# A written-out order for the attention part of a fused layer: which turn of a unit does the row maxima, the transposes and the values

## The chip, the cores and the metric

The kernel runs on one core of one Trainium2 chip. The metric is the time on the device in microseconds (us) for one execution of the whole program, the median over several runs. Three runs of the kernel before gave 925.94 us (median), between 924.27 and 928.21 us. The execution that the profiler recorded took 924.12 us, and its span from the first to the last instruction is 922.2 us.

## The reference, cut to what matters

x has 4 batches of 1024 rows of 128 numbers. One layer is computed: a layernorm with a scale and a shift from a small conditioning input, causal attention with 16 heads of 8 numbers and a rotary embedding, a gated residual, a second layernorm, and a mixture of 8 experts with the two best weighted. The change touches the attention alone:

```
scores = jnp.einsum('bnqh,bnkh->bnqk', q, k) / scale
causal = jnp.tril(jnp.ones((l, l), bool))
scores = jnp.where(causal, scores, jnp.finfo(scores.dtype).min)
attn = jax.nn.softmax(scores, axis=-1)
ctx = jnp.einsum('bnqk,bnkh->bnqh', attn, v)
...
y = jnp.einsum('tei,ehi->teh', jax.nn.silu(h1) * h3, w2)
out = jnp.einsum('te,teh->th', expert_w, y)
```

## The kernel before

The program has three parts. First come the norms, the projections and the rotary embedding, and the splitting of q and k into a rounded and a rest part, written to scratch in memory. Then comes the attention, and then the expert part, in a loop over 8 chunks of 512 rows. Only the attention is changed.

Attention is done in 16 **units**. A unit is 4 heads of one batch, all 1024 rows. Its q and k lie in one of three buffers, loaded by 8 DMAs (`load_unit`, L335 on), which wait until the unit three before has given its last values (`units_done`). For one unit five kinds of work are done:

- **Pieces.** The softmax needs the row maxima before the exponentials. A piece (`max_piece`, L991) computes scores with the queries on the partitions into a pair of banks of PSUM (L1008), adds the causal mask by small matmuls where it is a diagonal piece (L1014), and VectorE reduces the pair to negated maxima (L787, `reduce_piece`). A unit has 20 pieces: numbers 0 to 5 for the first 512 queries, 6 to 19 for the others. They go through two pairs of banks in turn, `bank_of`: what comes at place p waits until VectorE has emptied place p - 2 (`emptied`).
- **Turns of the maxima**, N0 and N1. After the last piece of a half, VectorE joins and splits the maxima (`split_neg`, L795 to L800), TensorE transposes them (`turn_neg`, L1022), VectorE copies them out (`read_neg`, L808) and SyncE sends them by 4 DMAs (L353) into rows of q. The scores of that half wait for these DMAs (`neg_loaded`).
- **Scores.** `score` (L1066) computes keys by queries in 12 **key steps** q0 to q11 with 512 or fewer columns, in pairs of banks out of a ring of three. ScalarE takes the exponential of each of the two banks of a pair (an **item**, L607). A new pair waits until the first item of the pair before it is done (`score_banks_free`). GpSimd masks the diagonal blocks (L453).
- **Values.** `weigh_values` (L1044) multiplies the exponentials of one key step with v, two key steps behind the scores.
- **Turns of the context**, T0 and T1. ScalarE copies each half of the result out (`evacuate_context`, L615), TensorE transposes it in 4 matmuls (`turn_context`, L1029) and VectorE divides by the sums (L815, L817).

Pieces, N0, N1, T0 and T1 share the two pairs of banks, so VectorE and TensorE do them in the same order.

TensorE's order is one loop over key steps with 4 **slots** each, 48 slots in a unit. In slot 0 and, in key steps with 4 items, in slot 2 it issues a pair of scores of the key step two ahead of the values. In slot 1 it issues the values. At the end of each slot come the pieces and turns that `FILLS` has there. Slot numbers below count from the values of key step 0, so that slot 0 begins with the scores of key step 2. `vector_banks` works `FILLS` out by a rule. It spreads the pieces of the next unit, in the order of their numbers, over the slots by their estimated cost, 12 slots (`EARLY`) ahead of time. N0 of a unit stands ahead of its piece 9, N1 ahead of piece 3 of the unit after, T0 in slot 18 and T1 in slot 2 of the next unit. Everything of unit 0 and the early pieces of unit 1 stand in a prologue ahead of the first scores (slot -1). The last unit has no pieces beside it.

Of the kernel before, what the change touches and what calls it, by code (L numbers as in the profile page):

```python
# [30 lines left out]
CH = 512  # L31
NCH = B * L // CH
NB = L // P
CB = CH // P
G = 4
UNITS = B * NH // G
# [19 lines left out]
def key_steps():  # L56

    out = []
    for c in range(2):
        for kb in range(CB * (c + 1)):  # L60
            out.append((c, kb, max(0, kb - CB * c) * P))
    return out


KEYS = key_steps()
NQ = len(KEYS)
# [3 lines left out]
def score_items():  # L70

    out, begin = [], []
    for q, (_, _, off) in enumerate(KEYS):
        begin.append(len(out))
        out += [(q, hs) for hs in (((0, 1), (2, 3)) if 2 * (CH - off) <= CH else ((0,), (2,), (1,), (3,)))]
    return out, begin + [len(out)]


ITEMS, FIRST_ITEM = score_items()
NI = len(ITEMS)  # L80
SLOTS = G * NQ
VALUES_SLOT = 1
CTX_AT = [CB * G + 2, SLOTS + 2]


def max_pieces():

    def of(qb, c0, w, part):
        banks = [((0, 1), (2, 3))] if 2 * w <= CH else [((0,), (2,)), ((1,), (3,))]
        return [(b, qb, c0, w, part) for b in banks]  # L90

    out = []
    for qb in range(CB):
        out += of(qb, 0, (qb + 1) * P, 2)
    first = len(out)
    for qb in range(CB, NB):
        out += of(qb, CH, (qb - CB + 1) * P, 1) + of(qb, 0, CH, 0)
    return out, first


PIECES, FIRST_CHUNK_PIECES = max_pieces()
NP = len(PIECES)
NEG0_AT = FIRST_CHUNK_PIECES + 3
NEG1_AT = 3
EARLY = 3 * G
PIECE, NEG, CTX = "piece", "neg", "ctx"


def vector_banks():

    step = [(CH - KEYS[(q + 2) % NQ][2]) * G for q in range(NQ)]
    time = [(step[n // G] + 200 * (FIRST_ITEM[n // G + 1] - FIRST_ITEM[n // G])) / G for n in range(SLOTS)]
    cost = [150 + 2 * w * len(banks[0]) for banks, _, _, w, _ in PIECES]
    fills, place = {}, {}

    def fill(slot, kind, unit, which):
        place[kind, unit, which] = len(place)  # L120
        fills.setdefault(slot, []).append((kind, unit, which))

    def piece(slot, v, m):
        if m == NEG0_AT:
            fill(slot, NEG, v, 0)
        if m == NEG1_AT and v:
            fill(slot, NEG, v - 1, 1)
        fill(slot, PIECE, v, m)

    for m in range(NP):  # L130
        piece(-1, 0, m)
    begins = [(v, m, v + sum(cost[:m]) / sum(cost) - sum(time[SLOTS - EARLY:]) / sum(time))
              for v in range(1, UNITS) for m in range(NP)]
    i = 0
    while begins[i][2] < 1:
        piece(-1, *begins[i][:2])
        i += 1
    for s in range(SLOTS * UNITS):
        u, n = divmod(s, SLOTS)
        now = u + 1 + sum(time[:n + 1]) / sum(time)  # L140
        while i < len(begins) and begins[i][2] < now:
            piece(s, *begins[i][:2])
            i += 1
        if s == SLOTS * (UNITS - 1) - G:
            fill(s, NEG, UNITS - 1, 1)
        for c in range(2):
            if s >= CTX_AT[c] and (s - CTX_AT[c]) % SLOTS == 0:
                fill(s, CTX, (s - CTX_AT[c]) // SLOTS, c)
    fill(SLOTS * UNITS, CTX, UNITS - 1, 1)
    assert i == len(begins) and len(place) == UNITS * (NP + 4)  # L150
    return fills, place


FILLS, PLACE = vector_banks()


def build(nc, x, w_in5, cols_in, wo, wgT, w1T, w3T, w2T, cT, wmod,
# [6 lines left out]
    with ExitStack() as ctx:  # L164
# [3 lines left out]
        def sem(name):  # L168
            return ctx.enter_context(nc.semaphore(name))
# [90 lines left out]
        S = {n: sem(n) for n in names}  # L260
# [263 lines left out]
        def _(act):  # L524
# [75 lines left out]
            def exp(u, n):  # L600

                q, heads = ITEMS[n]
                off, at = KEYS[q][2], NI * u + n
                act.wait_ge(S["scores_ready"], at + 1)
                if n == FIRST_ITEM[q] and NQ * u + q >= BUFS:
                    act.wait_ge(S["probs_given_back"], NQ * u + q + 1 - BUFS)
                nc.scalar.activation(probs[:, q % BUFS, heads[0]:heads[-1] + 1, off:],  # L607
                                     ps[:, at % SCORE_RING, 0:len(heads) * (CH - off)].rearrange("p (h w) -> p h w", h=len(heads)),
                                     ACT.Exp, scale=float(HD) ** -0.5).then_inc(S["score_banks_free"], 1)

            def evacuate_context(u, c):
                act.wait_ge(S["probs_given_back"], NQ * u + (CB, NQ)[c])
                if u:
                    act.wait_ge(S["filled"], PLACE[CTX, u - 1, c] + 1)
                nc.scalar.activation(cat[:, c, :], ps[:, B_CTX, :], ACT.Copy).then_inc(S["ctx_evac"], 1)  # L615

            for u in range(UNITS):
                for n in range(NI):
                    exp(u, n)
                    if n == FIRST_ITEM[1] + 2 and u:  # L620
                        evacuate_context(u - 1, 1)
                    if n == FIRST_ITEM[CB + 1] + 2:
                        evacuate_context(u, 0)
            evacuate_context(UNITS - 1, 1)

# [80 lines left out]
        def _(dve):  # L706
# [8 lines left out]
            n = 1  # L715
# [73 lines left out]
            def split_neg(v, c):  # L789

                dst = neg_split[:, c]
                src = neg[:, 2]
                dve.wait_ge(S["emptied"], PLACE[PIECE, v, NP - 1 if c else FIRST_CHUNK_PIECES - 1] + 1)
                if c:
                    nc.vector.tensor_tensor(negm[:], neg[:, 0], neg[:, 1], ALU.min).then_inc(S["neg_min"], 1)  # L795
                    dve.wait_ge(S["neg_min"], v + 1)
                    src = negm[:]
                nc.vector.tensor_copy(dst[:, :, 0, :], src).then_inc(S["neg_hi"], 1)
                dve.wait_ge(S["neg_hi"], 2 * v + (c + 1))
                nc.vector.tensor_tensor(dst[:, :, 1, :], src, dst[:, :, 0, :].bitcast(F32), ALU.subtract  # L800
                                        ).then_inc(S["neg_lo"], 1)
# [21 lines left out]
            for slot in range(-1, SLOTS * UNITS + 1):  # L823
                for kind, u, which in FILLS.get(slot, ()):
                    if kind == PIECE:
                        reduce_piece(u, which)
                        if which in (FIRST_CHUNK_PIECES - 1, NP - 1):
                            split_neg(u, int(which == NP - 1))
                    elif kind == NEG:
                        read_neg(u, which)  # L830
                    else:
                        finish_context(u, which)
# [105 lines left out]
        def _(pe):  # L938
# [56 lines left out]
            def max_piece(v, m):  # L995

                banks, qb, c0, w, part = PIECES[m]
                k = v % BUFS
                if m == 0:
                    pe.wait_ge(qk_loaded[k], 16 * UNIT_DMAS * (v // BUFS + 1))  # L1000
                bank = bank_of(PLACE[PIECE, v, m])
                heads, first = len(banks[0]), banks[0][0]

                def rows(n):
                    return slice(PAIR * n, PAIR * (n + 1))

                for n in range(2):
                    last = mm(ps[:, bank + n, 0:heads * w], q_s[k][rows(n), qb * P:(qb + 1) * P],  # L1008
                              k_s[k][rows(n), first:first + heads, c0:c0 + w], start=True, stop=True)
                if part:  # L1010
                    for part_rows, keys in enumerate((P, PAIR)):
                        for n in range(2):
                            half, dst = rows(n), ps[:, bank + n, 0:heads * w].rearrange("p (h w) -> p h w", h=heads)
                            last = mm(dst[:, :, w - keys:], identb[half, part_rows, :],  # L1014
                                      maskb[half, part_rows, P - keys:].unsqueeze(1).broadcast_to([PAIR, heads, keys]),
                                      start=False, stop=True, skip_group_check=True)
                last.then_inc(S["filled"], 1)
# [68 lines left out]
            for g in range(NQ * UNITS + 2):  # L1086
                for j in range(G):
                    if g < NQ * UNITS:
                        score(*divmod(g, NQ), j)
                    if g >= 2:  # L1090
                        if j == VALUES_SLOT:
                            weigh_values(*divmod(g - 2, NQ))
                        fill_banks(G * (g - 2) + j)
            fill_banks(SLOTS * UNITS)
# [163 lines left out]
```

## Time and profile before

| what | value |
|---|---|
| runs of the kernel before | 925.94 us median, 924.27 to 928.21 |
| the profiled execution | 924.12 us, span 922.2 us |
| TensorE matmul busy | 793.0 us (86%) |
| VectorE, ScalarE, GpSimd busy | 675.4, 553.3, 374.5 us |
| mean granted TensorE clock | 0.950 |
| the expert part, from about 640 us | 282 us |
| one unit of attention in the steady stretch | 30.3 us |

The page's strip of 40 slices has the three parts: a first part of about 2.5 slices, the attention to slice 25, a short join with a dip of the clock, and the expert part with TensorE at 9 tenths in each slice. In the middle of the attention the same pattern of instructions comes back every unit, so one unit read with care stands for the others. The times of a row in the trace are its start and how long it took. Neighbouring matmuls overlap, so it is the distance between two starts that tells how long an operation holds TensorE.

### The profile page before, as it was taken

The page shows a single profiled execution, that of the slowest core. Times are in us where ns is not written, and L with a number is a line of the kernel's source. Part 1 is how long each engine was busy: PE and PEld are TensorE (multiplying, and loading weights), DVE is VectorE, ACT ScalarE, POOL GpSimd, SP SyncE. Part 2 cuts the span into 40 slices and gives each one's busy share as a digit, 9 for nine tenths or more (in the row PEclk, how much of TensorE's full clock was granted, in tenths as well). Part 3 has the DMA queues.
Part 4 walks back from the last instruction along what each step waited for, and adds up shares of the span by engine and source line. Part 5 has one row for each costly group of instructions (what it writes and reads, how often), then busy time and mean ns, then how long its engine had stood idle before and what let it go on. Part 6 is the DMA issues. An engine that isn't in the chain of part 4 may idle for free.

```text
span 922.2 us, 15179 instructions
## 1 busy us (share of the span) xinstructions
PE 793.0 (86%) x5440; PEld 465.6 (50%) x5440; DVE 675.4 (73%) x1020; ACT 553.3 (60%) x1063; POOL 374.5 (41%) x378
## 2 busy tenths in 40 slices
PE   5986889888988898889888988747999999999997
PEld 4543334333333333333333332645877877877875
DVE  5897588887877787778777860567777777777775
ACT  4931666676666666666766677544555555555553
POOL 6760122112211221122113224653766766667664
PEclk9985899999999999999999999957999999999998
DMA  6595411011101110111011000004232221221310
GB/s 210 177 297 171 150 38 26 13 38 39 36 3 38 38 36 4 38 38 37 3 38 38 1 2 2 1 1 120 58 68 60 77 68 52 80 70 48 80 35 11
DMA packets 33113, 53.98 MB, mean 59 GB/s; under 512 B 4768, under 2 KB 14496, under 8 KB 32544
## 3 DMA queue, kind: packets, MB, share of 16 engines
q1 hardware_dynamic: 31312, 50.48, 19.3%
q10 hardware_dynamic: 1744, 2.73, 0.8%
q8 instruction: 36, 0.59, 0.3%
q14 instruction: 21, 0.17, 0.1%
HBM read 37.34 MB, written 15.34 MB: 57 GB/s over the span
## 4 chain that ended last, share of the span: by engine, by line
PE 44%; POOL 20%; issue 13%; DVE 11%; ACT 10%; DMA 1%; POOLq 0%; DVEq 0%; ACTq 0%; SPq 0%
POOL gw_f L519 18%; PE ps L1044 15%; PE ps L1066 12%; PE ps L1008 9%; DVE neg L787 8%; ACT probs L607 6%; PE ps L1014 2%; PE ps L1029 2%; DMA x_sb<-in_x 1%; PE ps L971 1%; PE ps L972 1%; ACT k L573 1%; ACT xn L642 1%; ACT g_hi L683 1%; PE ps L965 1%
## 5 line engine op out<-in xcount | busy, mean ns | idle before, releaser
L787 DVE TENSOR_REDUCE neg<-ps 128x2 f32<-128x1024 f32 (+2 forms) x320 | 351.6, 1116 | 98.8 <-PE ps L1014 60.8
L607 ACT ACTIVATE probs<-ps 128x512 f32<-128x512 f32 (+2 forms) x640 | 320.5, 555 | 154.0 <-PE ps L1066 148.7
L453 POOL TENSOR_SCALAR_AFFINE_SELECT probs<-probs 128x512 f32<-128x512 f32 x128 | 81.6, 637 | 404.9 <-ACT probs L607 404.9
L519 POOL TENSOR_TENSOR gw_f<-g_f,wb 128x512 f32<-128x512 f32 x128 | 187.3, 1477 | 98.5 <-DVE g_f L898 98.4
L1066 PE MATMUL ps<-q,k 64*128 64x512 f32 (+3 forms) x768 | 150.5, 416 | 46.0 <-ACT probs L607 45.7
L1008 PE MATMUL ps<-k,q 64*128 64x512 f32 (+2 forms) x640 | 146.0, 453 | 28.9 <-DVE neg L787 28.1
L1044 PE MATMUL ps<-probs,v_unit 128*32 128x512 f32 (+3 forms) x1536 | 168.2, 511 | 0.4 <-POOL probs L453 0.2
L903 DVE TENSOR_TENSOR g_lo<-gw_f,g_hi 128x512 fp32r<-128x512 f32 x128 | 115.5, 903 | 53.8 <-ACT g_hi L683 53.6
L1066 PEld LDWEIGHTS ps<-q,k 64*128 64x128 f32 x768 | 68.8, 189 | 129.2 <-ACT probs L607 122.1
L683 ACT ACTIVATE g_hi<-gw_f 128x512 fp32r<-128x512 f32 x128 | 80.7, 632 | 73.9 <-POOL gw_f L519 67.0
L1008 PEld LDWEIGHTS ps<-k,q 64*128 64x128 f32 x640 | 63.1, 194 | 109.4 <-DVE neg L787 56.5
L679 ACT ACTIVATE s_f<-ps 128x512 f32<-128x512 f32 x128 | 75.9, 593 | 58.1 <-PE ps L1168 58.1
L898 DVE TENSOR_TENSOR g_f<-ps,s_f 128x512 f32<-128x512 f32 x128 | 87.4, 684 | 21.7 <-ACT s_f L679 20.4
L1166 PE MATMUL ps<-h_hi,w_hi 128*128 (+1 forms) x256 | 100.6, 393 | 3.0 <-DVE logits L847 2.0
L1168 PE MATMUL ps<-h_hi,w_lo 128*128 (+1 forms) x256 | 100.2, 391 | 0.0
L1167 PE MATMUL ps<-h_lo,w_hi 128*128 (+1 forms) x256 | 100.1, 391 | 0.0
L1014 PE MATMUL ps<-maskb,identb 64*128 64x128 bf16 (+2 forms) x768 | 57.2, 229 | 0.0
L1166 PEld LDWEIGHTS ps<-h_hi,w_hi 128*128 128x128 f32 x256 | 48.4, 189 | 13.4 <-issue 2.0
L1177 PE MATMUL ps<-g_hi,w_hi 128*128 128x512 f32 x128 | 51.0, 398 | 4.0 <-DVE g_lo L903 4.0
L1167 PEld LDWEIGHTS ps<-h_lo,w_hi 128*128 128x128 f32 x256 | 48.5, 189 | 10.2
L1168 PEld LDWEIGHTS ps<-h_hi,w_lo 128*128 128x128 f32 x256 | 48.3, 189 | 10.2
L1044 PEld LDWEIGHTS ps<-probs,v_unit 128*32 128x32 f32 x1536 | 30.6, 108 | 41.0 <-issue 29.1
(115 smaller groups left out, 742.1 us busy)
## 6 DMA issues: line engine op xcount, KB each, us to landing
wb<-expert_w SPq DMA_DIRECT2D x64, 256.0 KB, 3.3
q<-q_split SPq DMA_DIRECT2D x64, 104.0 KB
k<-k_split SPq DMA_DIRECT2D x64, 96.0 KB
q_split<-qk_hi SPq DMA_DIRECT2D x16, 256.0 KB, 3.9
k_split<-qk_hi SPq DMA_DIRECT2D x16, 256.0 KB, 3.7
x_sb<-in_x SPq DMA_DIRECT2D x4, 512.0 KB, 4.3
q_split<-qk_lo SPq DMA_DIRECT2D x8, 256.0 KB, 4.0
k_split<-qk_lo SPq DMA_DIRECT2D x8, 256.0 KB, 3.8
```

Source lines behind the costliest of these rows:

```text
L519: nc.gpsimd.tensor_tensor(gw_f[:, f % AHEAD, :], g_f[:, f % AHEAD, :], wb[:, f // 2, :], ALU.mult).then_inc(S["gw_done"], 1)
L607: nc.scalar.activation(probs[:, q % BUFS, heads[0]:heads[-1] + 1, off:], ps[:, at % SCORE_RING, 0:len(heads) * (CH - off)].rearrange("p (h ...
L683: nc.scalar.activation(g_hi[:, f % AHEAD, :], gw_f[:, f % AHEAD, :], ACT.Copy).then_inc(S["ghi_done"], 1)
L787: nc.vector.tensor_reduce(dst, src, axis=X, op=ALU.max, negate=True).then_inc(S["emptied"], 1)
L898: nc.vector.tensor_tensor(g_f[:, f % AHEAD, :], ps[:, 2 * (f % 2) + 1, :], s_f[:, f % AHEAD, :], ALU.mult).then_inc(S["g_done"], 1)
L903: nc.vector.tensor_tensor(g_lo[:, f % AHEAD, :], gw_f[:, f % AHEAD, :], g_hi[:, f % AHEAD, :].bitcast(F32), ALU.subtract).then_inc(S["glo_ ...
L1008: last = mm(ps[:, bank + n, 0:heads * w], q_s[k][rows(n), qb * P:(qb + 1) * P], k_s[k][rows(n), first:first + heads, c0:c0 + w], start=Tru ...
L1044: last = mm(ps[32 * h:32 * h + 32, B_CTX, off:], v_unit[:, u % BUFS, kb, h, :], probs[:, q % BUFS, h, off:], start=kb == 0, stop=kb == CB ...
L1066: last = mm(ps[:, (at + bank) % SCORE_RING, i * w:(i + 1) * w], k_s[k][rows, h % 2, kb * P:(kb + 1) * P], q_s[k][rows, c * CH + off:(c + 1 ...
L1166: mm(bank, hi[:, fs], h2_hi[:, tok], start=True, stop=False)
L1167: mm(bank, hi[:, fs], h2_lo[:, tok], start=False, stop=False)
L1168: last = mm(bank, lo[:, fs], h2_hi[:, tok], start=False, stop=True)
```

## The change

The rule in `vector_banks` is replaced by a table for one unit. `PERIOD` names for each slot what stands there and for which unit, the next one (1), the one after (2) or the running one (0). The 20 pieces come in another order, in which those of the first half of unit u+2 are mixed between those of the second half of unit u+1. N0 stands in slot 10, N1 in slot 43, T0 in slot 42 and T1 in slot 47 of the same unit. N0, N1, T0 and T1 each stand in a slot without a piece. The values get a slot of their own for each key step (`VALUES_SLOT`), with slot 2 for key step 2, slot 0 for 5, 6 and 7, slot 3 for 9, and slot 1 for the others. ScalarE copies the second half of the context out one item earlier (`EVAC_ITEM`). As pieces no longer come by number, the load of a unit is waited for at the first piece by place (`FIRST_OF`), and the maxima are joined after the last piece by place of each half (`LAST_OF`). The instructions and their shapes are the same.

```diff
-VALUES_SLOT = 1
-CTX_AT = [CB * G + 2, SLOTS + 2]
+VALUES_SLOT = (1, 1, 2, 1, 1, 0, 0, 0, 1, 3, 1, 1)
+EVAC_ITEM = (2, 1)
...
-NEG0_AT = FIRST_CHUNK_PIECES + 3
-NEG1_AT = 3
-EARLY = 3 * G
...
+PERIOD = (
+    (0, PIECE, 1, 7), (3, PIECE, 1, 4), (8, PIECE, 1, 6), (8, PIECE, 1, 9), (10, NEG, 1, 0), (12, PIECE, 1, 8),
...
+)
...
+    most = max(ahead for _, _, ahead, _ in PERIOD)
+    for u in range(-most, UNITS + 2):
+        for slot, kind, ahead, which in PERIOD:
+            if 0 <= u + ahead < UNITS:
+                place[kind, u + ahead, which] = len(place)
+                fills.setdefault(min(max(-1, SLOTS * u + slot), SLOTS * UNITS), []).append((kind, u + ahead, which))
...
+FIRST_OF = {(v, in_turn(range(NP), v)[0]) for v in range(UNITS)}
+LAST_OF = {(v, c): in_turn(CHUNK_PIECES[c], v)[-1] for v in range(UNITS) for c in range(2)}
...
-                    if n == FIRST_ITEM[1] + 2 and u:
+                    if n == FIRST_ITEM[1] + EVAC_ITEM[1] and u:
...
-                if m == 0:
+                if (v, m) in FIRST_OF:
                     pe.wait_ge(qk_loaded[k], 16 * UNIT_DMAS * (v // BUFS + 1))
...
-                        if j == VALUES_SLOT:
+                        if j == VALUES_SLOT[(g - 2) % NQ]:
```

TensorE, around N0 of a unit in the steady stretch (ps<-q,k is a pair of scores, ps<-k,q a piece, maskb its mask, probs the values, neg_split the turn of the maxima). Before:

```order
L1066 MATMUL ps<-q,k 128x512 x2
L1044 MATMUL ps<-probs,v_unit 32x256 x4
L1008 MATMUL ps<-k,q 128x512 x2
L1066 MATMUL ps<-q,k 128x512 x2
L1022 MATMUL ps<-identf,neg_split 32x128
L1008 MATMUL ps<-k,q 128x512 x2
L1014 MATMUL ps<-maskb,identb 128x2x128 x2
L1014 MATMUL ps<-maskb,identb 128x2x64 x2
L1066 MATMUL ps<-q,k 128x512 x2
L1044 MATMUL ps<-probs,v_unit 32x128 x4
L1066 MATMUL ps<-q,k 128x512 x2
```

After the change the same place, with the line numbers of the changed kernel (L1055 scores, L997 and L1003 pieces, L1033 values, L1011 the turn):

```order
L1055 MATMUL ps<-q,k 128x512 x2
L997 MATMUL ps<-k,q 128x256 x2
L1003 MATMUL ps<-maskb,identb 128x256 x2
L1003 MATMUL ps<-maskb,identb 128x2x64 x2
L997 MATMUL ps<-k,q 128x512 x2
L1003 MATMUL ps<-maskb,identb 128x2x128 x2
L1003 MATMUL ps<-maskb,identb 128x2x64 x2
L1055 MATMUL ps<-q,k 128x512 x2
L1033 MATMUL ps<-probs,v_unit 32x256 x4
L1011 MATMUL ps<-identf,neg_split 32x128
L1055 MATMUL ps<-q,k 128x512 x2
L997 MATMUL ps<-k,q 128x512 x2
```

Piece 9 stood right behind the turn and now stands ahead of it with piece 6. Between the turn and the next piece there is now a pair of scores.

TensorE at the end of a unit, from the values of key step 11 on (cat is the turn of the context). Before:

```order
L1044 MATMUL ps<-probs,v_unit 32x128 x4
L1008 MATMUL ps<-k,q 128x512 x2
L1014 MATMUL ps<-maskb,identb 128x128 x2
L1014 MATMUL ps<-maskb,identb 128x64 x2
L1066 MATMUL ps<-q,k 128x384 x2
L1066 MATMUL ps<-q,k 128x256 x4
L1008 MATMUL ps<-k,q 128x512 x2
L1014 MATMUL ps<-maskb,identb 128x128 x2
L1014 MATMUL ps<-maskb,identb 128x64 x2
L1044 MATMUL ps<-probs,v_unit 32x512 x4
L1029 MATMUL ps<-identf,cat 128x128 x4
L1008 MATMUL ps<-k,q 128x256 x2
```

After the change:

```order
L1033 MATMUL ps<-probs,v_unit 32x128 x4
L997 MATMUL ps<-k,q 128x512 x2
L1003 MATMUL ps<-maskb,identb 128x128 x2
L1003 MATMUL ps<-maskb,identb 128x64 x2
L1055 MATMUL ps<-q,k 128x384 x2
L1018 MATMUL ps<-identf,cat 128x128 x4
L1055 MATMUL ps<-q,k 128x256 x4
L997 MATMUL ps<-k,q 128x512 x2
L1033 MATMUL ps<-probs,v_unit 32x512 x4
L997 MATMUL ps<-k,q 128x512 x2
L1003 MATMUL ps<-maskb,identb 128x128 x2
L1003 MATMUL ps<-maskb,identb 128x64 x2
```

The turn T1 moved from behind the values of key step 0 to between two pairs of scores that had nothing between them.

## Rows read from the trace of the kernel before

**Rows 1.** The page: busy time; share, instructions.

```profile
PE 793.0 (86%) x5440; PEld 465.6 (50%) x5440; DVE 675.4 (73%) x1020; ACT 553.3 (60%) x1063; POOL 374.5 (41%) x378
```

**Rows 2.** Stretches: PE, PEld, DVE, ACT, POOL busy; granted clock, DMA share, GB/s.

```profile
60.00:90.00 30.00, 20.76 (x110) 9.52 (x110) 27.16 (x33) 2.04 (x3) 3.64 (x4) 0.55 0.63 203
331.50:361.80 30.30, 26.33 (x242) 11.32 (x242) 24.37 (x32) 20.81 (x44) 5.44 (x9) 1.00 0.13 30
361.80:392.10 30.30, 26.54 (x238) 11.32 (x238) 23.67 (x31) 19.89 (x41) 5.15 (x9) 0.94 0.12 29
```

**Rows 3.** Waits of PE, 120 to 543 us: total, times, longest.

```profile
PE ps L1066 <- ACT probs L607: 34.3, 82, 0.6
PE ps L1008 <- DVE neg L787: 19.7, 28, 0.9
```

**Rows 4.** Timeline of PE: start, duration, what, idle before and releaser.

```profile
94.78 0.80 PE L1066 MATMUL ps<-q,k 64*128 64x256 f32 x4 [0.58 <-ACT probs L607]
...
317.05 0.50 PE L1008 MATMUL ps<-k,q 64*128 64x512 f32 x2 [0.88 <-DVE neg L787]
...
317.54 0.48 PE L1066 MATMUL ps<-q,k 64*128 64x512 f32 x2
317.95 0.43 PE L1044 MATMUL ps<-probs,v_unit 128*32 128x128 f32 x8
318.70 0.50 PE L1066 MATMUL ps<-q,k 64*128 64x512 f32 x2 [0.33 <-ACT probs L607]
319.04 0.39 PE L1008 MATMUL ps<-k,q 64*128 64x512 f32 x2
319.89 0.50 PE L1066 MATMUL ps<-q,k 64*128 64x512 f32 x2 [0.46 <-ACT probs L607]
320.23 0.40 PE L1008 MATMUL ps<-k,q 64*128 64x512 f32 x2
320.55 1.06 PE L1044 MATMUL ps<-probs,v_unit 128*32 128x512 f32 x8
321.55 0.50 PE L1066 MATMUL ps<-q,k 64*128 64x512 f32 x2
```

**Rows 5.** The same for PE, over one unit's seam.

```profile
340.43 0.50 PE L1066 MATMUL ps<-q,k 64*128 64x256 f32 x4 [0.58 <-ACT probs L607]
340.77 0.39 PE L1008 MATMUL ps<-k,q 64*128 64x512 f32 x2
341.00 0.26 PE L1014 MATMUL ps<-maskb,identb 64*128 64x128 bf16 x4
341.19 1.06 PE L1044 MATMUL ps<-probs,v_unit 128*32 128x512 f32 x8
342.18 0.66 PE L1029 MATMUL ps<-identf,cat 128*128 128x128 f32 x4
342.77 0.39 PE L1008 MATMUL ps<-k,q 64*128 64x256 f32 x2
...
344.61 0.39 PE L1066 MATMUL ps<-q,k 64*128 64x512 f32 x2
```

**Rows 6.** Timeline of DVE.

```profile
314.53 2.46 DVE L787 TENSOR_REDUCE neg<-ps 128x2 f32<-128x1024 f32 x2 [0.56 <-PE ps L1008]
316.91 0.27 DVE L808 CAST neg_t<-ps 32x128 fp32r<-32x128 f32 x1
337.76 0.27 DVE L808 CAST neg_t<-ps 32x128 fp32r<-32x128 f32 x1
```

**Rows 7.** Timeline of ACT.

```profile
318.05 1.78 ACT L607 ACTIVATE probs<-ps 128x512 f32<-128x512 f32 x3 [0.97 <-PE ps L1066]
```

**Rows 8.** Timeline of PE, first scores of key step 2 in the last unit.

```profile
553.62 0.50 PE L1066 MATMUL ps<-q,k 64*128 64x256 f32 x4 [0.58 <-ACT probs L607]
```

**Rows 9.** Timeline of SP's DMA queue: start of issue, duration.

```profile
340.67 0.41 SPq L343 DMA_DIRECT2D q<-q_split  x1
```

**Rows 10.** DMA busy tenths in 40 slices of 331 to 362 us.

```profile
DMA  0000000000000456877500000000000000000000
```

More of the change, by code:

```diff
@@ L102 @@
 NP = len(PIECES)
-NEG0_AT = FIRST_CHUNK_PIECES + 3
-NEG1_AT = 3
-EARLY = 3 * G
 PIECE, NEG, CTX = "piece", "neg", "ctx"
+PERIOD = (
+    (0, PIECE, 1, 7), (3, PIECE, 1, 4), (8, PIECE, 1, 6), (8, PIECE, 1, 9), (10, NEG, 1, 0), (12, PIECE, 1, 8),
+    (14, PIECE, 1, 17), (15, PIECE, 1, 16), (19, PIECE, 1, 11), (19, PIECE, 2, 1), (22, PIECE, 1, 14),
+    (23, PIECE, 1, 15), (26, PIECE, 1, 13), (27, PIECE, 1, 10), (30, PIECE, 1, 18), (30, PIECE, 2, 2),
+    (34, PIECE, 2, 3), (38, PIECE, 1, 19), (40, PIECE, 2, 0), (42, CTX, 0, 0), (43, NEG, 1, 1), (44, PIECE, 2, 12),
+    (45, PIECE, 2, 5), (47, CTX, 0, 1),
+)
@@ L109, in vector_banks @@
 def vector_banks():
-    step = [(CH - KEYS[(q + 2) % NQ][2]) * G for q in range(NQ)]
-    time = [(step[n // G] + 200 * (FIRST_ITEM[n // G + 1] - FIRST_ITEM[n // G])) / G for n in range(SLOTS)]
-    cost = [150 + 2 * w * len(banks[0]) for banks, _, _, w, _ in PIECES]
     fills, place = {}, {}
[L119 to L148, printed above, removed]
@@ L149, in vector_banks @@
-    fill(SLOTS * UNITS, CTX, UNITS - 1, 1)
-    assert i == len(begins) and len(place) == UNITS * (NP + 4)
+    most = max(ahead for _, _, ahead, _ in PERIOD)
[4 more added lines that the diff above has]
+                fills.setdefault(min(max(-1, SLOTS * u + slot), SLOTS * UNITS), []).append((kind, u + ahead, which))
+    assert len(place) == UNITS * (NP + 4)
@@ L151, in vector_banks, with in_turn @@
     return fills, place
 FILLS, PLACE = vector_banks()
+def in_turn(pieces, v):
+    return sorted(pieces, key=lambda m: PLACE[PIECE, v, m])
+CHUNK_PIECES = (range(FIRST_CHUNK_PIECES), range(FIRST_CHUNK_PIECES, NP))
+FIRST_OF = {(v, in_turn(range(NP), v)[0]) for v in range(UNITS)}
+LAST_OF = {(v, c): in_turn(CHUNK_PIECES[c], v)[-1] for v in range(UNITS) for c in range(2)}
 def build(nc, x, w_in5, cols_in, wo, wgT, w1T, w3T, w2T, cT, wmod,
@@ L619, in _ @@
                     exp(u, n)
-                    if n == FIRST_ITEM[1] + 2 and u:
+                    if n == FIRST_ITEM[1] + EVAC_ITEM[1] and u:
                         evacuate_context(u - 1, 1)
-                    if n == FIRST_ITEM[CB + 1] + 2:
+                    if n == FIRST_ITEM[CB + 1] + EVAC_ITEM[0]:
                         evacuate_context(u, 0)
@@ L792, in split_neg @@
                 src = neg[:, 2]
-                dve.wait_ge(S["emptied"], PLACE[PIECE, v, NP - 1 if c else FIRST_CHUNK_PIECES - 1] + 1)
+                dve.wait_ge(S["emptied"], PLACE[PIECE, v, LAST_OF[v, c]] + 1)
                 if c:
@@ L826, in _ @@
                         reduce_piece(u, which)
-                        if which in (FIRST_CHUNK_PIECES - 1, NP - 1):
-                            split_neg(u, int(which == NP - 1))
+                        for c in range(2):
+                            if which == LAST_OF[u, c]:
+                                split_neg(u, c)
                     elif kind == NEG:
```

## The prediction

> **What bounds the kernel now.** I read the page first. TensorE's matmuls are busy for 793.0 us or 86% of the span, more than any other engine [rows 1], so what TensorE waits for is what time can be won. The view of stretches then cuts the attention into units. One steady unit takes 30.3 us, in which TensorE is busy 26.33 us, VectorE 24.37 us and ScalarE 20.81 us [rows 2]. The three are all near the period and none fills it. TensorE is idle for 3.97 us of each unit. The view of waits says for what. Over 14 units it waited 34.3 us in 82 places for an exponential, and 19.7 us in 28 places for VectorE's reduction [rows 3]. That is 54.0 / 14 = 3.9 us a unit, so these two waits are all of the idle time.
>
> The timeline shows how each kind arises. For the exponentials: a pair of scores starts at 318.70 and the next at 319.89, 1.19 us later, with only one piece between them, and TensorE stood still for 0.46 us [rows 4]. The first score of a pair is ready about 0.50 us after its start, its exponential takes 0.60 us and a little passes on each side, and then the next pair may start. So pairs can't follow each other faster than 1.19 us, and TensorE needs other work of 0.85 us between them. A piece alone gives 0.32 to 0.34 us (320.23 to 320.55). With the values in between no wait is seen (320.55 to 321.55 is 1.00 us, and the pair behind has no idle time) [rows 4]. For VectorE: N0 is a light item in the ring of two bank pairs. The piece behind it must wait until the piece ahead of it is reduced. VectorE ends that at 314.53 + 2.46 = 316.99 [rows 6] and the piece starts at 317.05, after 0.88 us idle [rows 4]. The wait from one start to the next is 0.05 to 0.15 us longer than the idle time shown, as the pipeline has to fill again.
>
> **The parts of the change.** No instruction is added or removed, so the busy times stay. All of the effect comes from order. I walked through one unit in the new order, with the distances between starts from the rows:
> - a pair of scores 0.34 us ahead of a piece and 0.41 ahead of values, 0.28 for 384 or 128 columns;
> - a piece 0.33 us, with its mask 0.38 to 0.49 (340.77 to 341.19 is 0.42);
> - values 1.00, 0.79, 0.57 and 0.36 us for 512, 384, 256 and 128 columns; T 0.59, N 0.25 us [rows 4, 5];
> - VectorE 1.23 us for a piece of 1024 columns (2.46 for two), 0.96 for 768 and 0.68 for 512, 0.27 for the copy of N [rows 6], about 0.6 for a split and 0.55 for a T;
> - ScalarE 0.60 us for the first exponential of 512 columns and 0.49 to 0.59 more for each next (1.78 for three) [rows 7], 0.49 for the copy of the context.
>
> With TensorE at 0 at the scores of key step 2, the new order gives these starts (S scores, V values, numbers are pieces, the wait in brackets):
> q0: S 0, piece 7 0.56 (0.22 for VectorE), V 0.90, piece 4 1.90.
> q1: S 2.33, V 2.68. q2: S 3.47, 6 3.81, 9 4.18, S 4.67, V 5.05, N0 5.62.
> q3: S 5.84, 8 6.38 (0.20 VectorE), V 6.71, S 7.07, 17 7.41, 16 8.11 (0.27 VectorE).
> q4: S 8.58, V 9.00, S 10.00, 11 10.34, 1 10.67.
> q5: S 11.17, V 11.59, S 12.59, 14 12.93, 15 13.31 (0.05).
> q6: S 13.77 (0.13 ScalarE), V 14.20, S 15.20, 13 15.54, 10 15.92.
> q7: S 16.37 (0.12 ScalarE), V 16.74, S 17.74, 18 18.02, 2 18.40 (0.05).
> q8: S 18.78, V 19.13, 3 20.13. q9: S 20.51, 19 20.79, V 21.12.
> q10: S 21.91, 0 22.25, V 22.62, S 23.19, T0 23.53, N1 24.35 (0.24 VectorE).
> q11: S 24.63, 12 24.94 (0.03), V 25.32, 5 25.68, S 26.11, T1 26.64 (0.25, the copy of the context).
> The next unit's S of key step 2 would start at 27.23 us.
>
> Against the 30.29 us between the two such pairs of before (310.14 in the unit ahead by the same pattern, 340.43 [rows 5]), 3.1 us go. The waits sum to 1.6 us, where before they are about 4.7 from start to start. Without any wait both orders need about 25.6 us, which agrees. What goes: the 0.88 and 0.53 us behind N0 and N1, since the two items behind each have a pair of scores or the long chain of VectorE covered; and most of ScalarE's waits, since from q4 to q7 the pair with the values is followed by one with two pieces (0.34 + 0.33 + 0.49 = 1.16 us, nearly the 1.19). What comes instead: pieces in twos lead VectorE by more than it can reduce, hence the waits of pieces 8 and 16.
>
> T1 stands in slot 47 and waits for ScalarE's copy, which waits for the values of q11. ScalarE ends the second item of key step 1 at 25.97, later than these values (25.7), and copies until 26.58. T1 waits 0.25 us, with the scores of key step 2 behind it. These scores have waited 0.58 us for ScalarE before [rows 5], so T1 mostly fills their hole. If the copy were one item later it would cost some 0.5 us more; if it came free, 0.25 less. Values in slot 2 (q2) or 3 (q9) give probs back later. Their first reader is the exponential three key steps on, at 6.3 us for q2's (done at 5.7), so nothing waits.
>
> The table puts the first piece of unit u+2 in slot 19, where it stood in slot 36. Its q and k come by 8 DMAs, which start 2.64 us after the copy of N1 ended (337.76 + 0.27 = 338.03, 340.67) [rows 6, 9] and are done by 346.5, seven slices of 0.775 us from 341.1 [rows 10], so 5.8 us after their start. In the new order that copy ends at 25.2, the load begins at 27.8, that is 0.6 us into the next unit, and is done at 6.4. Piece 1 comes at 10.67. There are 4.3 us to spare.
>
> The DMAs of N1 must land before the first scores of key step 4. Before, 344.61 - 338.03 = 6.6 us were enough without a wait [rows 5, 6]. Now there are 30.70 - 25.2 = 5.5 us. No row shows less, so up to 1.1 us a unit is the bound; I take 0, as the load behind it begins when the fourth DMA has been issued, 2.64 us on.
>
> Many starts in the walk are only 0.02 to 0.05 us behind what they need (S 4.67, 18.78 and 11.17; 10 at 15.92), and such misses only add. I add 0.3 us and take 27.5 us a unit. The bounds are 25.7, with no wait at all, and 30.3 + 1.1.
>
> **The sum.** Units 0 to 14 have pieces beside them. Unit 14 has none of the unit after and less to win, so I count 14.5 units: 14.5 x (30.3 - 27.5) = 40.6 us. Against it stands the prologue, where VectorE is the bound (27.16 of 30 us [rows 2]) and which now holds six pieces of unit 1 in place of five. That adds 0.96 us, less 0.2 at N0; I take 0.8 as lost, since VectorE isn't the bound later. Unit 15 and the expert part don't change (T0 of unit 15 falls between values that wait for the mask). Units of 30.3 us from 94.78 to 553.62 [rows 4, 8] are 30.6 on the mean, with a few dips of the clock to 1.2 GHz (0.94 in one stretch [rows 2]) at about 1.5 us each; I leave them. 924.1 - 40.6 + 0.8 = 884.3 us for an execution like the profiled one, which took 1.8 us less than the median of the runs (that would be 886.1). I give 885 us, between the two.
>
> **A rule from the notes.** The Trainium skill (Perfetto Trace Analysis, Identifying the Most-Contended Engine and Optimization Strategy) says that the same gap repeating on the engine that should be saturated can mean that there are too few buffers. By that rule the 82 gaps would be the price of the ring of three banks, which the change leaves alone. The gaps do repeat here, 0.3 to 0.6 us each. It is the third rival below.
>
> **The rivals.**
> 1. *The walk is too kind.* Small waits come back at the hairline starts, or N1's DMAs are late. At 28.5 us a unit the time is 924.1 - 14.5 x 1.8 + 0.8 = 898.8 us. For it speaks that everything is timed to a few hundredths. Against it, that the distances, summed without the waits, agree with the unit of before to 0.1 us.
> 2. *All waits go*, 25.7 us a unit: 858 us. VectorE's 24.37 us with only two bank pairs speak against it.
> 3. *No change: the buffers set the period*, 30.3 us: 924.9 us. For it, the ring and the bank pairs are as before. Against it, scores behind values wait for nothing [rows 4].
> 4. *Slower: piece 1 of unit u+2 waits for its load.* This mechanism decides once the load takes more than 10.1 us from its start (now 5.8). The chain from load to load then sets the period, and it eats the gain of 2.8 us when the load takes 12.9. At 14 us the time is 924.9 + 14.5 x 1.1 = 941 us. The earlier start of the piece by 17 slots speaks for it, the 4.3 us to spare against it.
>
> **How the numbers follow.** The forecast has 0.70, with its own range from 876 to 894 us (27.0 to 28.1 us a unit). Rival 1 has 0.13, rival 2 0.05, rival 3 0.05 and rival 4 0.07. A measurement of this kernel can tell about 0.5% from no change. Faster is 0.70 + 0.13 + 0.05 = 0.88, same 0.05, slower 0.07. The range from 872 to 906 us leaves out rivals 3 and 4, most of rival 2 and a little of rival 1.
>
> **What would show it.** The distance from one pair of scores with four 256-column matmuls to the next should be near 27.5 us. TensorE's waits for the exponentials should fall from 2.5 us a unit to under 0.7, and for VectorE stay near 1.1, now at pieces 8 and 16 and N1 instead of behind N0. T1 should have an idle time of about 0.2 us ahead of it. First scores come about 0.8 us later. An idle time ahead of the piece in slot 19, or of the first scores of key step 4, with a DMA as its releaser would show rival 4 or N1's late rows. The forecast is wrong if the period is above 28.1, or if the expert part shifts by more than its clock explains.

## The result and the profile after

The changed kernel takes 877.17 us (median of 4 runs, 876.55 to 882.2) where the kernel before takes 925.11 us (4 runs beside it). The ratio is 0.9489, with a 95% interval from 0.9446 to 0.9532. The forecast was 885 us and faster. The profiled execution took 876.55 us, 47.6 us less than that of before. Of the runs below two lie far above the others of their kernel, one of 1773.99 us (T1 in slot 47) and one of 939.53 us (holes filled); they count in the medians and not in the ratios.

The page of the kernel after answers to [rows 1]:

```profile
span 874.6 us, 15179 instructions
PE 794.2 (91%) x5440; PEld 467.6 (53%) x5440; DVE 670.8 (77%) x1020; ACT 556.2 (64%) x1063; POOL 375.8 (43%) x378
```

The busy times are the same within 1% and the span is shorter. So nothing became faster by itself, and what went is idle time. The view of waits, TensorE's in 120 to 500 us (some 14 units), where [rows 3] had 34.3 and 19.7 us in a stretch of 423 us:

```profile
PE ps L997 <- DVE neg L775: 2.8, 14, 0.2
PE ps L1055 <- ACT probs L595: 0.7, 2, 0.5
```

There is one wait for VectorE in each unit, of 0.2 us, and nearly none for an exponential. The view of stretches, one unit, against the second row of [rows 2]:

```profile
200.00:227.34 27.34, 26.71 (x244) 11.48 (x244) 23.98 (x32) 20.99 (x42) 6.66 (x10) 1.00 0.14 33
```

TensorE is busy for 26.7 of 27.34 us. The timeline of TensorE in the kernel after shows where one of those units begins, then the place of N0, then the next unit's start. Line L1055 is a pair of scores, L997 a piece, L1003 its mask, L1033 values, L1018 the turn of the context and L1011 that of the maxima.

```profile
291.46 0.50 PE L1055 MATMUL ps<-q,k 64*128 64x256 f32 x4
...
297.09 0.28 PE L1011 MATMUL ps<-identf,neg_split 128*32 128x128 f32 x1
297.31 0.50 PE L1055 MATMUL ps<-q,k 64*128 64x512 f32 x2
297.76 0.50 PE L997 MATMUL ps<-k,q 64*128 64x512 f32 x2
...
299.58 0.50 PE L997 MATMUL ps<-k,q 64*128 64x512 f32 x2 [0.20 <-DVE neg L775]
...
317.77 0.42 PE L1055 MATMUL ps<-q,k 64*128 64x384 f32 x2
318.24 0.63 PE L1018 MATMUL ps<-identf,cat 128*128 128x128 f32 x4
318.80 0.51 PE L1055 MATMUL ps<-q,k 64*128 64x256 f32 x4
```

From 291.46 to 318.80 are 27.34 us, where it was 30.29. Behind N0 comes a pair of scores after 0.22 us, and the piece behind that starts 0.45 us later, where 0.34 would be enough, so it waits about 0.1 us; before, the piece waited 0.88 us [rows 4]. The only wait with a name is that of piece 16.

**Where the 47.6 us come from.** I compare the two traces at four marks: the first scores of 256 columns a unit has for key step 10 (they are easy to find, one each unit), and the first transposes behind the attention.

| stretch | before | after | difference |
|---|---|---|---|
| start to key step 10 of unit 0 | 118.21 | 118.95 | +0.7 |
| from there through 14 units | 428.2 | 382.6 | -45.6 |
| to the transposes behind the attention | 33.1 | 31.6 | -1.5 |
| to the end | 342.7 | 341.5 | -1.2 |

The 14 units divide again. In the kernel before 11 of them took 30.26 to 30.31 us and three took 31.64 to 31.78 us. In the kernel after all 14 took 27.30 to 27.35 us. So 14 x 2.95 = 41.3 us come from the order, and 4.3 us from the three long units. A row of stretches and two of the timeline of the kernel before show what is in such a unit:

```profile
287.90:291.30 3.40, 3.20 (x14) 0.89 (x16) 2.25 (x2) 2.11 (x5) 0.00 (x0) 0.52 0.03 7
285.26 0.51 PE L1008 MATMUL ps<-k,q 64*128 64x512 f32 x2 [0.88 <-DVE neg L787]
289.25 1.93 PE L1044 MATMUL ps<-probs,v_unit 128*32 128x512 f32 x8
```

The granted clock is 0.52 in the first row, which is the lower level of 1.2 GHz, and the values take 1.93 us in place of 1.06. It fell at 288.03 us, 2.8 us behind the wait of 0.88 us at N0, with two waits for exponentials of 0.33 and 0.45 us in between. The two other falls, at 380.19 and 472.35 us, came at the same place, 2.6 and 2.5 us behind this wait, so in every third unit only, though the waits are the same in each. The kernel after has the clock at 1.00 through all 14 units.

The start of the kernel after holds 2.1 us that aren't the change's. Its first half has the same code, but the projections came late in this execution:

```profile
49.68 1.02 PE L972 MATMUL ps<-h_t,w_proj 128*128 128x512 f32 x2
```

and in the kernel after the same matmuls:

```profile
51.80 1.02 PE L961 MATMUL ps<-h_t,w_proj 128*128 128x512 f32 x2
```

First scores came at 87.95 us before and at 91.26 after, 3.3 us later, of which 1.2 us are the prologue's own. Unit 0 makes up 2.6 us of it by key step 10, which leaves the 0.7 us of the table.

### The profile page after: what moved, and what is told of

Read it like the earlier page. It is cut to its first block, busy times and chain, and to the rows that moved or that the text cites. A ratio compares the mean times of both kernels' runs of the same rounds, so it can differ in the third digit from the quotient of the medians.

```text
span 874.6 us, 15179 instructions
## 1 busy us (share of the span) xinstructions
PE 794.2 (91%) x5440; PEld 467.6 (53%) x5440; DVE 670.8 (77%) x1020; ACT 556.2 (64%) x1063; POOL 375.8 (43%) x378
## 4 chain that ended last, share of the span: by engine, by line
PE 48%; POOL 20%; issue 13%; DVE 9%; ACT 7%; DMA 2%; POOLq 0%; DVEq 0%; ACTq 0%; SPq 0%
POOL gw_f L507 19%; PE ps L1033 17%; PE ps L1055 14%; PE ps L997 8%; DVE neg L775 4%; ACT probs L595 4%; PE ps L1018 2%; PE ps L1003 2%; DMA x_sb<-in_x 1%; PE ps L960 1%; PE ps L961 1%; ACT k L561 1%; ACT g_hi L671 1%; PE ps L954 1%; DVE g_f L887 1%
## 5 line engine op out<-in xcount | busy, mean ns | idle before, releaser
L775 DVE TENSOR_REDUCE neg<-ps 128x2 f32<-128x1024 f32 (+3 forms) x320 | 344.5, 1114 | 53.7 <-PE ps L997 31.1
L1055 PE MATMUL ps<-q,k 64*128 64x512 f32 (+3 forms) x768 | 154.9, 427 | 13.5 <-ACT probs L595 9.4
L1033 PE MATMUL ps<-probs,v_unit 128*32 128x512 f32 (+3 forms) x1536 | 164.8, 502 | 0.1
L997 PE MATMUL ps<-k,q 64*128 64x512 f32 (+2 forms) x640 | 135.8, 446 | 13.2 <-DVE neg L775 10.9
L1055 PEld LDWEIGHTS ps<-q,k 64*128 64x128 f32 x768 | 67.9, 187 | 128.5 <-ACT probs L595 104.4
L997 PEld LDWEIGHTS ps<-k,q 64*128 64x128 f32 x640 | 62.9, 192 | 68.5 <-DVE neg L775 42.8
L1003 PE MATMUL ps<-maskb,identb 64*128 64x128 bf16 (+2 forms) x768 | 57.4, 228 | 0.0
L1033 PEld LDWEIGHTS ps<-probs,v_unit 128*32 128x32 f32 x1536 | 30.4, 108 | 37.9 <-issue 21.7
```

Source lines behind the costliest of these rows:

```text
L775: nc.vector.tensor_reduce(dst, src, axis=X, op=ALU.max, negate=True).then_inc(S["emptied"], 1)
L1033: last = mm(ps[32 * h:32 * h + 32, B_CTX, off:], v_unit[:, u % BUFS, kb, h, :], probs[:, q % BUFS, h, off:], start=kb == 0, stop=kb == CB ...
L1055: last = mm(ps[:, (at + bank) % SCORE_RING, i * w:(i + 1) * w], k_s[k][rows, h % 2, kb * P:(kb + 1) * P], q_s[k][rows, c * CH + off:(c + 1 ...
```

## The experiments

All kernels but three are built on the changed one. For each I give the unit's period (from scores to the same scores of the next unit, in its trace), the number of units lengthened by a fall of the clock, out of 14, and the time. The ratio is to the runs of the kernel before that stood beside it.

| kernel | us a unit | long units | median us | ratio to before, 95% |
|---|---|---|---|---|
| before | 30.28 | 3 | 925.11 | 1 |
| after | 27.33 | 0 | 877.17 | 0.9489 (0.9446 to 0.9532) |
| values in slot 1 | 27.90 | 0 | 886.19 | 0.9576 (0.9547 to 0.9605) |
| pieces by number | 28.03 | 0 | 883.49 | 0.9551 (0.9524 to 0.9577) |
| before, turns apart | 29.43 | 1 | 909.09 | 0.9828 (0.9801 to 0.9855) |
| before, T1 in slot 47 | 30.07 | 5 | 925.12 | 0.999 (0.9968 to 1.0012) |
| copy one item later | 28.20 | 6 | 898.59 | 0.9686 (0.9631 to 0.9742) |
| the same, wait filled | 28.15 | 0 | 888.71 | 0.961 (0.9569 to 0.9652) |
| load later | 34.1 | 13 | 973.38 | 1.0513 (1.0466 to 1.0559) |
| before, holes filled | 30.28 | 4 | 926.51 | 1.0008 (0.9983 to 1.0033) |
| scores in the prologue | 27.33 | 0 | 879.65 | 0.949 (0.9433 to 0.9546) |
| last unit filled | 27.33 | 0 | 875.88 | 0.9465 (0.9442 to 0.9488) |
| scores, load and filling | 27.33 | 0 | 870.28 | 0.94 (0.9376 to 0.9423) |
| scores and load | 27.33 | 0 | 868.92 | 0.9393 (0.9374 to 0.9411) |

**Values in slot 1 everywhere.**

```diff
-VALUES_SLOT = (1, 1, 2, 1, 1, 0, 0, 0, 1, 3, 1, 1)
+VALUES_SLOT = (1, 1, 1, 1, 1, 1, 1, 1, 1, 1, 1, 1)
```

> The changed kernel with the values in slot 1 of every key step. Theory W (TensorE's waits by order set the unit): key step 2 has its values ahead of the second pair of scores, which then comes 0.57 us later, and with it the exponentials and the pair behind N0; in key step 9 piece 19 comes 0.8 us later and N1 behind it. So 0.5 to 0.8 us more a unit, 27.9 to 28.1, and 885 to 889 us. Rival V (the place of the values is free, as they wait for nothing): 27.34 us a unit and 877 us.

The unit took 27.90 us, 0.57 more, and the time was 886.19 us. The values wait for nothing themselves, but what stands behind them comes later, and that decides. In each unit N1 now waits 0.44 us for VectorE and the pair of scores behind N0 0.47 us for an exponential, 6.1 and 7.0 us in 120 to 500 us, where the changed kernel has none and 0.7. 15 x 0.57 = 8.6 us of the 9.0. The run doesn't tell the share of key step 2 from that of key step 9.

**The same slots, pieces in the order of their numbers.** `PERIOD` has pieces 5 to 19 of the next unit and 0 to 4 of the one after in the same 20 places.

```diff
-    (0, PIECE, 1, 7), (3, PIECE, 1, 4), (8, PIECE, 1, 6), (8, PIECE, 1, 9), (10, NEG, 1, 0), (12, PIECE, 1, 8),
+    (0, PIECE, 1, 5), (3, PIECE, 1, 6), (8, PIECE, 1, 7), (8, PIECE, 1, 8), (10, NEG, 1, 0), (12, PIECE, 1, 9),
...
```

> The changed kernel with the same slots, turns and values, but the 20 pieces in the order of their numbers. Theory W: pieces in twos are now of 1024 columns more often, VectorE needs up to 0.5 us more where it is late already (N0, N1, key steps 4 to 7), 0.3 to 0.9 us a unit more, 881 to 890 us. Rival M (the mixed order carries the gain, the slots do little): back to 29.5 us a unit or more, over 905 us.

28.03 us a unit and 883.49 us. So the mixed order of the pieces is worth 0.70 us a unit, a quarter of the gain, and the slots carry more of it. The time rose by 6.3 us, less than 15 x 0.70 = 10.5. In its trace key step 10 of unit 0 came 4.0 us earlier than in the changed kernel (114.97 against 118.95). Of that, 3.0 us are the first part, which was late in the changed kernel's execution; the rest may be the prologue, which holds one piece less, of 768 columns.

**Before, with the turns apart.** Only the piece behind N0 and the piece behind N1 move.

```diff
-    (11, NEG, 1, 0), (11, PIECE, 1, 9), ... (43, NEG, 1, 1), (43, PIECE, 2, 3)
+    (11, NEG, 1, 0), (12, PIECE, 1, 9), ... (43, NEG, 1, 1), (44, PIECE, 2, 3)
```

> The kernel before with one thing changed: the piece behind N0 and the piece behind N1 stand one slot later, so that a pair of scores comes between the turn and the piece. Theory W: the waits of 0.88 and 0.53 us behind N0 and N1 go nearly, in part against later waits for ScalarE, so 0.8 to 1.3 us a unit less (29.0 to 29.5), 906 to 913 us. Rival B (the ring of banks sets the period, a wait that goes comes back elsewhere): 30.3 us and 925.

29.43 us a unit, 0.85 less, and 909.09 us. Two numbers moved by one slot give a third of the change's gain. The waits of TensorE in 120 to 500 us of the kernel before, and of this one:

```profile
PE ps L1066 <- ACT probs L607: 30.5, 73, 0.6
PE ps L1008 <- DVE neg L787: 17.4, 25, 0.9
```

```profile
PE ps L1074 <- ACT probs L614: 40.1, 90, 0.6
```

The 17.4 us for VectorE are gone wholly, and the waits for exponentials grew by 9.6 us. So of the waits that are taken away by themselves something more than half comes back at the next limit, the ring of three score banks. One unit of the 14 is still a long one, though no wait of this kernel is over 0.6 us. Its clock fell at 332.16 us, at the second of these waits:

```profile
329.50 0.44 PE L1074 MATMUL ps<-q,k 64*128 64x384 f32 x2 [0.47 <-ACT probs L614]
331.94 0.62 PE L1074 MATMUL ps<-q,k 64*128 64x256 f32 x4 [0.58 <-ACT probs L614]
```

The change got rid of both kinds of wait at once.

**Before, with T1 in slot 47** and its copy one item earlier.

```diff
-    (2, CTX, -1, 1), ...
+    ..., (47, CTX, 0, 1),
-EVAC_ITEM = (2, 2)
+EVAC_ITEM = (2, 1)
```

> The kernel before with T1 moved from slot 2 of the next unit to slot 47 and its copy by ScalarE one item earlier. Theory W: T1 fills the hole of 0.58 us ahead of the scores of key step 2 and leaves key step 0 shorter by 0.59 us: 0.3 to 0.6 us a unit less, 916 to 921 us. Rival B: 30.3 us and 925, or slower by up to 0.3 us a unit as T1 waits for the copy.

30.07 us a unit, 0.21 less, under the 0.3 to 0.6 expected. The waits for exponentials in 120 to 500 us fell from 30.5 to 23.0 us, but T1 now waits for its copy, 5.2 us in all. The time stayed at 925.12 us, since 5 units had a fall of the clock where the kernel before had 3, at 1.4 to 1.5 us each. All five came 2.4 to 3.0 us behind the wait of 0.88 us at N0. One part of the change alone can win on the period and lose it to the clock.

**The copy one item later.**

```diff
-EVAC_ITEM = (2, 1)
+EVAC_ITEM = (2, 2)
```

> The changed kernel with ScalarE's copy of the second half of the context one item later, as it was before. Theory W: T1 in slot 47 now waits for the exponential of the second pair of key step 1 (ready 0.45 us after its scores) and for the copy, so about 1.0 us longer, and the scores of key step 2 behind it; a part is made up later: 0.5 to 1.0 us a unit more, 27.9 to 28.4, 885 to 892 us. Rival C (the copy's place is free, since T1 has a hole to fall in): 27.34 and 877.

28.20 us a unit, 0.87 more, as expected, but 898.59 us, over the range. The timeline of TensorE in this kernel:

```profile
237.71 0.42 PE L1055 MATMUL ps<-q,k 64*128 64x384 f32 x2
239.29 1.08 PE L1018 MATMUL ps<-identf,cat 128*128 128x128 f32 x4 [1.16 <-DVE neg L775]
240.29 0.80 PE L1055 MATMUL ps<-q,k 64*128 64x256 f32 x4
```

T1 waits 1.16 us. (The view names VectorE, whose event came long before; the copy ended at 239.14 us, and in one unit the view names it, `<- ACT cat L603`.) The transposes and the scores behind the wait take 1.08 and 0.80 us, where they take 0.63 and 0.50: the clock has fallen. It did so in 6 of 14 units, in each second one from the third on, and always within 0.4 us of the end of this wait. In the other 8 the wait was as long and the clock stayed. 15 x 0.87 + 6 x 1.5 = 22 us, near the loss of 21.4.

**The same kernel with the wait filled.** Four spare matmuls of 512 columns go into the unused bank of T1's pair.

```diff
                 bank = bank_of(PLACE[CTX, u, c])
+                if c and u < UNITS - 1:
+                    k = (u + 1) % BUFS
+                    for _ in range(4):
+                        mm(ps[:, bank + 1, :], q_s[k][0:PAIR, 0:P], k_s[k][0:PAIR, 0, 0:CH], start=True, stop=True)
                 pe.wait_ge(S["ctx_evac"], 2 * u + (c + 1))
```

> The kernel of the copy one item later (28.2 us a unit, a wait of 1.16 us ahead of T1, 6 drops of the clock in units 1 to 14), with four spare matmuls of 512 columns, 0.86 us, issued into a bank that nothing reads, in that wait. Theory D: the unit stays at 28.2 us, the drops go to 0 or 1, 887 to 891 us. Rival P (drops don't hang on this wait): 5 or more drops, 896 to 900 us.

The unit stayed at 28.15 us and no unit of 14 had a fall. The median is 888.71 us, 10 less. The same place in its trace (L1019 are the four spare matmuls, and the transposes are back at 0.66):

```profile
321.27 1.19 PE L1019 MATMUL ps<-k,q 64*128 64x512 f32 x4
322.42 0.66 PE L1022 MATMUL ps<-identf,cat 128*128 128x128 f32 x4
323.01 0.51 PE L1059 MATMUL ps<-q,k 64*128 64x256 f32 x4
```

This shows for this wait that TensorE's idleness brings the falls: the period is the same to 0.05 us, the work that counts is the same, only the idle time in that one wait is gone, and the falls with it. The falls are counted in one profiled execution of each kernel; the times of the four runs each, 892.1 to 899.4 and 885.5 to 894.0 us, go the same way with a little overlap.

**Before, with the holes ahead of scores filled.** Pieces 10, 15, 17 and 18 issue their plain matmuls again.

```diff
+EXTRA = {10: 2, 15: 2, 17: 1, 18: 1}
...
-                for n in range(2):
+                for n in (0, 1) * (1 + EXTRA.get(m, 0)):
```

> The kernel before, with the two plain matmuls of pieces 10 and 15 issued three times and those of pieces 17 and 18 twice (they write the same numbers again). The extra 0.2 to 0.5 us fall into TensorE's waits for exponentials. Theory D (the short drops to 1.2 GHz in the attention come where TensorE's work is thin, so that the change lost them by closing the waits): a unit of 30.3 to 30.6 us, but the 3 drops in units 1 to 14 go to 0 or 1, and the time is 920 to 928 us. Rival P (the drops come by themselves in fixed distances): 3 or more drops, 925 to 932 us.

30.28 us a unit, but 4 long units and 926.51 us: the expectation for the clock was wrong here, and the numbers are those of its rival. The waits in 120 to 500 us show which holes had been filled:

```profile
PE ps L1009 <- DVE neg L788: 17.4, 25, 0.9
PE ps L1067 <- ACT probs L608: 11.4, 25, 0.6
```

The waits for exponentials fell from 30.5 to 11.4 us, but the waits behind N0 and N1, 17.4 us, were left, and so was the one of 0.58 us ahead of the scores of key step 2. The falls moved. None of the four came behind N0 any more, although its 0.88 us are there in each unit as before. All four came at the seam of two units, 2.6 to 2.9 us behind the wait at N1 and at most 0.35 us behind the wait ahead of key step 2. The first of them fell at 158.44 us:

```profile
155.60 0.44 PE L1009 MATMUL ps<-k,q 64*128 64x384 f32 x2 [0.53 <-DVE neg L788]
158.12 0.55 PE L1067 MATMUL ps<-q,k 64*128 64x256 f32 x4 [0.58 <-ACT probs L608]
```

So a single long wait is neither needed nor enough. The same pair of a wait of about 0.5 and one of 0.58 us stands ahead of the fall with the turns apart, and behind N0 it was 0.88 us with short waits after it. Waits that lie close together seem to count together, but no run separates this. The falls also come every second, third or (once, here) fourth unit, while the waits are alike in every unit. So they don't come by themselves, as the filled wait shows, but which unit gets one is not told by its waits, and that stays open.

**The load later.** SyncE issues the load of unit u+2 behind N0's DMAs.

```diff
             for u in range(UNITS - 1):
+                load_neg(u + 1, 0)
                 if u + 2 < UNITS:
                     load_unit(u + 2)
-                for c in range(2):
-                    load_neg(u + 1, c)
+                load_neg(u + 1, 1)
```

> The changed kernel with SyncE's order changed: the load of unit u+2 is issued after the DMAs of N0 of unit u+1, not ahead of them. Theory L (the fourth rival of the prediction as a mechanism, 5.8 us a load and then the first piece of unit u+2 in slot 19): the load begins at about 8.8 us into the unit and ends at 14.6, the piece stands at 10.7 and stops TensorE for about 4 us, of which 1 us is made up: 30.3 to 31.4 us a unit, 920 to 938 us, slower than the change by 5% or more. Rival H (the load takes less, or others hide it): under 28.5 us a unit, under 895 us.

973.38 us, slower than before by 5%, and 34.1 us a unit, more than the 31.4 expected. TensorE's waits in 120 to 500 us and the place in its timeline:

```profile
PE ps L997 <- DMA k<-k_split: 58.3, 11, 6.1
318.88 0.79 PE L997 MATMUL ps<-k,q 64*128 64x512 f32 x2 [5.19 <-DMA k<-k_split]
320.48 1.93 PE L1033 MATMUL ps<-probs,v_unit 128*32 128x512 f32 x8
```

The piece in slot 19 waits 5.2 us where I had 4, and behind it the clock is low (values at 1.93 us), in 13 units of 14, which makes the rest. So the fourth rival is a real mechanism of this order. The change is safe from it by 4 us in its steady units: in its trace the load is first issued 0.5 us into the unit, its transfers end at 6.1, and the piece in slot 19 comes at 10.6.

**Scores of key steps 0 and 1 of unit 0 in the prologue**, issued behind places 21, 23, 24 and 26 of the 28.

```diff
+EARLY_SCORES = (21, 23, 24, 26)
...
+                    if slot == -1 and n in EARLY_SCORES:
...
+                        score(0, i // 2, 2 * (i % 2))
...
-                    if g < NQ * UNITS:
+                    if 2 <= g < NQ * UNITS:
```

> The changed kernel with the 4 pairs of scores of key steps 0 and 1 of unit 0 issued between the last pieces of the prologue, where TensorE waits for VectorE, and not behind them. Theory: VectorE sets the prologue's end, ScalarE is idle there, and the 6.8 us from the first scores to those of key step 2 shrink to about 2: 3 to 6 us less, 871 to 874 us. Rival: the scores wait for the DMAs of N0 or for the table load of ScalarE and hold up pieces behind them: no change or up to 2 us slower.

The scores of key step 2 came at 90.13 us in place of 98.09, but those of key step 10 only at 117.36 in place of 118.95, and the time was 879.65 us, no gain. The timeline shows where it went:

```profile
106.80 0.79 PE L998 MATMUL ps<-k,q 64*128 64x512 f32 x2 [5.05 <-DMA k<-k_split]
```

Here the fourth rival struck, in unit 0. The first piece of unit 2 now came before its load, which stands behind three loads of expert weights of 1 MB each. Besides, in the profiled execution the clock was low from 515.9 to 536.4 us, in the last unit, and from the scores of key step 10 in unit 14 to the transposes behind the attention it took 39.4 us in place of 31.6. That was one of its two runs of 882.8 us; the others took 875.4 and 876.5.

**Scores and load.** The load of unit 2 goes ahead of the three weight loads.

```diff
+            load_unit(2)
             for n, src in enumerate((w1T, w3T, w2T)):
                 sp.dma_start(w_in[:, n, :], src).then_inc(S["w_in_loaded"], 16)
             for u in range(UNITS - 1):
-                if u + 2 < UNITS:
+                if u and u + 2 < UNITS:
```

> As the run with all three edits, without the spare matmuls in the last unit. Theory: 870 to 873 us where the clock holds in the last unit and 5 us more in the runs where it falls. Against the run with all three it tells what the spare matmuls are worth. Rival (the early load changes nothing): 875 to 877 us as with the scores alone.

868.92 us, 5 runs from 868.18 to 869.29, the fastest kernel together with the one that has all three edits: 6.1% under the kernel before, and 1% under the changed one.

**The last unit filled, alone and with both.** The last unit has no pieces, and each second pair of scores has a wait of 0.68 us ahead of it.

```diff
+                        if g - 2 >= NQ * (UNITS - 1) + 2 and g < NQ * UNITS and j == 2 and (g % NQ) not in (2, 3, 10, 11):
...
+                            keep_busy(B_MAX + 1, 3)
```

> The changed kernel with spare matmuls in the last unit, three of 512 columns behind the second pair of scores of key steps 0 and 1 of the second half and on, into a bank that nothing reads; they fit the 0.68 us waits for ScalarE. Theory D (a fall to 1.2 GHz follows thin stretches of TensorE): no fall in the last unit in any run, so the time is 876 to 878 us in all runs, and none at 882. Rival P: falls come in some runs as before, 877 or 882.

> The changed kernel with the scores of key steps 0 and 1 of unit 0 in the prologue, the load of unit 2 issued ahead of the three loads of expert weights, and the spare matmuls in the last unit. The 5.05 us wait for unit 2's load in unit 0 that the run with the scores alone showed should go: first scores of key step 2 at about 90 us, those of the last unit at about 502, and 869 to 872 us. Rival: the earlier start is lost in the clock or the join, 875 or more.

Alone it gave 875.88 us (874.47 to 876.28), with the other two 870.28 us (866.64 to 870.4). No run of either was slow by 5 us, but neither was any of the five without the spare matmuls. In the profiled executions the stretch with the last unit took 32.1 us with the spare matmuls and 31.6 without, alone and with both. So they bring nothing that can be measured where the clock holds, and whether thin work in the last unit made the one run of 882.2 us of the changed kernel is not settled.

## Why the prediction was right, and where it was off

- *TensorE's waits are all there is to win, 3.9 us a unit.* Right: TensorE is busy for 26.3 to 26.5 us of a unit before and 26.7 after, and the idle time fell to 0.6 us.
- *The walk through the unit: 27.23 us.* Measured 27.33, and every start of the unit at 291.46 us is within 0.2 us of the walk's. Of the waits it listed, piece 16's is there (0.20 us in the idle column). The one at N1 showed up one step later, at piece 12, which started 0.58 us behind the scores in place of 0.31. By the starts T1 waited about 0.2 us and pieces 7 and 8 about 0.1 each, not 0.25, 0.22 and 0.20.
- *The waits for VectorE stay near 1.1 us a unit.* The idle column shows 0.2 us. By the starts it is about 0.8, as small waits don't appear there.
- *0.3 us for hairline starts.* Too much, 0.1 us was lost. With 27.33 in place of 27.5 the sum of 14.5 units is 42.8 us and not 40.6. The term was mis-sized by 2 us.
- *The dips of the clock: "I leave them".* This is the step that failed. It took the falls for a part of the surroundings that the change would leave alone. They went from 3 to 0, worth 4.3 us in the 14 units. The run with the wait filled shows that idle time brings falls, and none of the seven kernels built on the changed one that have no wait over 0.5 us in their steady units had one in these 14. That it is the same in the kernel before is argued from this, as no run there took the falls away wholly. With the term mis-sized above, it makes 6.5 of the 8 us between forecast and result.
- *The prologue, 0.8 us.* 1.2 us measured, beside a first part that was 2.1 us late in the profiled run.
- *The copy one item later costs 0.5 us.* It costs 0.87 us a unit, and the clock on top.
- *First rival, the walk too kind.* No. *Second, all waits go (25.7 us).* No, but nearly: it counted distances between starts, and 1.7 us of those are still small waits that the idle column hardly shows. *Third, the buffers set the period.* The run with the turns apart gives it a part of the truth: something more than half of the wait for VectorE came back as waits for the score ring. *Fourth, the load.* Not in the change, by the margin that was worked out, but it appears when the load comes 8.6 us later or the scores of the first unit 6 to 8 us earlier.
- *The rule of the Trainium skill* (Perfetto Trace Analysis, Optimization Strategy), that the same gap again and again can mean too few buffers: with the same three score banks and two bank pairs the 82 gaps of [rows 3] fell to 2. The measurement decides; here they meant an order.

## What to carry to other kernels

Where engines hand work to each other through few buffers, count what each engine must do between two hand-overs, and lay the work out so that each engine has something to do in every step; a light item in a ring (a small transpose) should not stand directly ahead of a heavy one. Distances between starts from one steady period are enough to lay out a whole period by hand to 0.1 us. When an order pulls work forward, follow its loads too, and the first round of the loop apart from the others.

## What the hardware showed that was not expected

In the steady units, the kernel with the late load aside, TensorE's clock fell from 2.4 to 1.2 GHz in 1 to 6 of 14 units, depending on the kernel, and each fall cost 1.4 to 1.6 us, more than any single wait ahead of it. These waits were short: one of 1.16 us; one of 0.88 us with one or two of 0.33 to 0.46 us behind it; or one of 0.47 to 0.53 us with one of 0.58 us behind it. Four spare matmuls in the wait of 1.16 us took the falls from 6 to 0 and 10 us off the kernel. Filling 48 of 73 waits for exponentials in the kernel before left 4 falls, at another place. A wait can thus cost twice, once by its length and once by the clock, and filling some of the waits can move the falls instead of ending them.
